# Scatters of edge records moved from a linear stage into the pass before it, in a four-layer graph network

## What was changed

In the source pass each of the 110 groups now sends 3 columns of target records, 330 in all instead of 300. With the 12 ahead of it and 37 in each of the two linear stages after it, all 416 are then sent, so the third linear stage sends none. Its load of the records is issued by SyncE behind the stage's weight loads instead of by GpSimd behind the last sends. GpSimd's constants there are as before.

```diff
--- before.py
+++ after.py
@@ -36,7 +36,7 @@
 D_SRC, D_DST, D_REL, D_LOC, D_W, D_TYPE, D_WORDS = 0, 1, 2, 3, 4, 5, 8
 
 S_LOC, S_W, S_IDX, S_WORDS = RBF, RBF + 1, RBF + 2, RBF + 4
-EARLY, BESIDE, LAST = 12, 300, 30
+EARLY, BESIDE = 12, 3
 CB = 5
 BANK = 512
 NBK = 4
@@ -584,9 +584,9 @@
                         pool.indirect_dma_start(msg[q][:, u, :], None, table,
                                                 bass.IndirectOffsetOnAxis(ap=rec_i[q][:, u, S_IDX:S_IDX + 1], axis=0))\
                             .then_inc(gathered[q], 16)
-                    for j in range(EARLY + n * BESIDE // groups, EARLY + (n + 1) * BESIDE // groups):
+                    for j in range(EARLY + n * BESIDE, EARLY + (n + 1) * BESIDE):
                         send_target(pool, g, j, placed_d)
-                pool.wait_ge(placed_d, 16 * (EARLY + BESIDE))
+                pool.wait_ge(placed_d, 16 * (EARLY + groups * BESIDE))
 
             @block.tensor
             def _(pe):
@@ -2122,22 +2122,18 @@
 
 
 
-
-    def __init__(self, g, digits, by_node, begin):
-        self.g, self.digits, self.by_node, self.begin = g, digits, by_node, begin
+    def __init__(self, g, digits, by_node):
+        self.g, self.digits, self.by_node = g, digits, by_node
 
     def load(self, sp, loaded):
-        pass
+        g = self.g
+        sp.dma_start(g.edge_d[:, :, :].rearrange("p t w -> p (t w)"), g.rec_d).then_inc(loaded, 16)
 
     def finish(self, sp, loaded):
-        sp.wait_ge(loaded, 16 * (self.g.EC - self.begin) + 16)
+        sp.wait_ge(loaded, 16)
 
     def make(self, pool, loaded, made):
-        g, link, digits, by_node = self.g, chain(pool, made), self.digits[:, :], self.by_node
-        for j in range(self.begin, g.EC):
-            send_target(pool, g, j, loaded)
-        pool.wait_ge(loaded, 16 * (g.EC - self.begin))
-        pool.dma_start(g.edge_d[:, :, :].rearrange("p t w -> p (t w)"), g.rec_d).then_inc(loaded, 16)
+        link, digits, by_node = chain(pool, made), self.digits[:, :], self.by_node
         place, digit = (flat(self.g.sums)[:, k:k + 1] for k in range(2))
         link(pool.memset(digits, 0.0))
         link(pool.memset(by_node[:, :, :], 0.0))
@@ -2245,13 +2241,13 @@
             g.at_d = esb("at_d", [P, g.EC], I32)
             g.by_src.blk = esb("blk_s", [P, g.NT], I32)
             filter_by_source(core, g, h_table, sums)
-        sent, last = EARLY + BESIDE, g.EC - LAST
-        half = (sent + last) // 2
+        sent = EARLY + BESIDE * (g.NT // U)
+        half = (sent + g.EC) // 2
         with nc.sbuf_tensor("m", [P, g.NB, D], F32) as m:
             linear(core, g, [sums[:, :, 0:D]], [[w["L0_gnn_Wo1"]]], bias_at["bo1"], "ssp", dst=m,
                    side=Targets(g, sent, half))
             linear(core, g, [m[:, :, :]], [[w["L0_gnn_Wo2"]]], bias_at["bo2"], dst=g.x, plus=[(g.x, 2.0)], norm=(),
-                   side=Targets(g, half, last))
+                   side=Targets(g, half, g.EC))
 
 
         with nc.sbuf_tensor("score", [P, g.NT, H], F32) as score, \
@@ -2260,7 +2256,7 @@
                     nc.sbuf_tensor("digits", [P, WORDS], BF16) as digits, \
                     nc.sbuf_tensor("by_node", [P, H, WORDS], BF16) as by_node:
                 linear(core, g, [g.x[:, :, :]], [[w["L1_gnn_Wk"], w["L1_gnn_Wv"], w["L1_gnn_Wq"]]],
-                       tables=[kv_table], side=Digits(g, digits, by_node, last), cut_into=q_parts)
+                       tables=[kv_table], side=Digits(g, digits, by_node), cut_into=q_parts)
                 score_pass(core, g, sums, q_parts, kv_table, score, type_hot, digits[:, :], by_node)
             value_pass(core, g, sums, score, type_hot)
         big = [sb(f"big{n}", [P, g.NB, D]) for n in range(2)]
```

## The program it belongs to

```python
def layer0(x, rbf, w, src, dst):                      # filter convolution
    h = x @ W_in2f
    Wij = (ssp(rbf @ Wf1 + bf1) @ Wf2 + bf2) * w
    m = segment_sum(h[dst] * Wij, src, n)
    return x + ssp(m @ Wo1 + bo1) @ Wo2 + bo2
...
x = layernorm(x + layer0(...))
# second layer: Q, K, V of the new x, then edge scores gathered by src, grouped by dst
K, V, Q = x @ Wk, x @ Wv, x @ Wq
score = einsum('ehd,ehd->eh', K[src], Q[dst]) / sqrt(32) + w
```

## Where the time went without the edit

| | |
|---|---|
| median of 3 runs | 6593.91 us (6592.03 to 6596.57) |
| the profiled execution | 6596.57 us, span 6594.8 us |
| busy share | PE 64%, DVE 47%, ACT 28%, POOL 68% |
| target sends, L376 | 416, mean 988 ns, issued from 682.7 to 1858.9 us |
| gathers of the source pass, L584 | 440, mean 1078 ns |

### Its profile

One profiled execution on the slowest core, in us unless ns is written; L12 is line 12 of the kernel. 1 busy time (PEld: TensorE's weight loads), 2 busy tenths in 40 slices (PEclk: granted clock), 3 DMA queues, 4 the chain that ended last, 5 costly groups with the idle time before them and its releaser, 6 DMA issues. The chain is left out here.

```text
span 6594.8 us, 75926 instructions
## 1 busy us (share of the span) xinstructions
PE 4219.8 (64%) x20428; PEld 2957.2 (45%) x20491; DVE 3130.8 (47%) x6389; ACT 1818.7 (28%) x4089; POOL 4481.3 (68%) x4303
## 2 busy tenths in 40 slices
PE   3000788888876666577697555455578867886554
PEld 2000566666544544366595333333344445554333
DVE  9500455555458888866645322232234444442223
ACT  1000566666435555366373000000000000000000
POOL 3777777777668888455421777677677757776775
PEclk6555899999889899799898677766778889987786
DMA  3111222222146666455201555555566644444333
GB/s 86 45 53 53 70 74 75 75 75 74 23 149 211 211 212 213 131 144 148 63 1 64 162 161 163 152 161 163 145 187 199 206 134 148 147 149 103 102 99 94
DMA packets 450732, 812.01 MB, mean 123 GB/s; under 512 B 144428, under 2 KB 300041, under 8 KB 443916
## 3 DMA queue, kind: packets, MB, share of 16 engines
q0 software_dynamic: 209808, 566.12, 30.4%
q1 hardware_dynamic: 240636, 242.29, 11.6%
HBM read 650.48 MB, written 157.63 MB: 123 GB/s over the span
## 5 line engine op out<-in xcount | busy, mean ns | idle before, releaser
L1455 POOL DMA_INDIRECT p_rows<-table,idx_s x1320 | 1285.4, 974 | 574.3 <-issue 377.0
L1500 PE MATMUL p_psA<-p_rows,p_hot 128*128 128x256 bf16 (+1 forms) x4840 | 928.5, 358 | 722.6 <-DMA p_rows<-table,idx_s 534.3
L1500 PEld LDWEIGHTS p_psA<-p_rows,p_hot 128*128 128x128 bf16 (+1 forms) x4840 | 636.1, 137 | 987.9 <-issue 840.2
L570 POOL DMA_INDIRECT rec_s<-p_rec_out,p_row_s x416 | 455.7, 1095 | 223.1 <-issue 126.2
L584 POOL DMA_INDIRECT p_space<-h_table,p_space x440 | 474.2, 1078 | 134.1 <-issue 134.1
L1455 POOL DMA_INDIRECT p_rows<-rel_table,edge_d x440 | 430.7, 979 | 178.9 <-issue 130.1
L1275 POOL DMA_INDIRECT p_rows<-rel_table,edge_d x440 | 437.0, 993 | 161.4 <-issue 133.2
L654 PE MATMUL p_psW<-p_wf,p_upto 128*128 128x256 f32 x1760 | 461.7, 421 | 118.2 <-DVE p_upto L803 117.4
L1739 POOL DMA_INDIRECT p_kg<-kv_table,edge_d x440 | 424.5, 965 | 146.4 <-issue 111.0
L376 POOL DMA_INDIRECT rec_d<-edge_d,norm x416 | 410.9, 988 | 158.3 <-issue 125.9
L1876 DVE TENSOR_REDUCE sums<-p_psM 128x8 f32<-128x1024 f32 x440 | 516.9, 1215 | 2.1 <-PE p_psM L1802 1.8
(11 more groups left out here) (342 smaller groups left out, 8803.2 us busy)
## 6 DMA issues: line engine op xcount, KB each, us to landing
v_sorted<-p_kg SPq DMA_DIRECT2D x110, 512.0 KB, 4.2
p_val<-v_sorted SPq DMA_DIRECT2D x110, 512.0 KB, 3.7
rel_table<-p_o SPq DMA_DIRECT2D x50, 1024.0 KB
p_rows<-table,idx_s POOLq DMA_INDIRECT x1320, 3.1
p_space<-rec_s SPq DMA_DIRECT2D x110, 136.0 KB, 2.1
p_rows<-rel_table,edge_d POOLq DMA_INDIRECT x880, 2.8
p_rec_out<-edge_attr SPq DMA_DIRECT2D x103, 128.0 KB, 2.3
table<-p_o SPq DMA_DIRECT2D x50, 192.0 KB
```

The source lines that it names most:

```text
L570: pool.indirect_dma_start(g.rec_s_rows, bass.IndirectOffsetOnAxis(ap=row_s[:, n * U + u:n * U + u + 1], axis=0), rec_out[q][:, u, :], None ...
L1455: pool.indirect_dma_start(rows[q][:, u, :], None, table, bass.IndirectOffsetOnAxis(ap=idx(n * U + u), axis=0))\
L1500: step = pe.matmul(psA[:, bass.ds(at[u], D)], hot[q][:, u, :], rows[q][:, u, c * D:(c + 1) * D], start=False, stop=(c == terms - 1), skip_ ...
```

## Timing with the edit

The edit cost 0.66% of the run time.

| | before | after |
|---|---|---|
| median | 6593.8 us (6592.03 to 6596.57) | 6638.99 us (6635.18 to 6648.09) |
| ratio, 95% interval | | 1.0066, 1.0051 to 1.0081 |
| the profiled execution's span | 6594.8 us | 6644.0 us |
| first gather of the source pass | 698.1 us | 696.1 us |
| last gather of the source pass | 1689.9 us | 1725.3 us |

The kernel became 0.66% slower, 45 us by the medians. At the start of the first linear stage the kernel after is already 39.5 us behind, and at the start of the score pass still 39.2 us: the three linear stages give nothing back. From the first gather to the last the source pass grew from 991.8 to 1029.2 us, which is 37.4 us; from the last gather to the next stage from 12.7 to 16.8 us, another 4.1 us (the pass began 2 us earlier in this execution).

What follows compares the result with a forecast made beforehand. It took the source pass to be bound by GpSimd's own issuing. From 6593.9 us it added 38.9 for 30 sends, took off 0 for the third linear stage and added 1 for the record load: 6634 us, between 6625 and 6643.

Steps and rivals of the forecast that it cites:

- the sum: Whole kernel: 6593.9 + 38.9 for the source pass - 0 for the third linear stage + 1 for the record load = 6634 us.
- The source pass is bound by GpSimd's issuing, so 30 sends more lengthen it in full: Source pass: GpSimd waits only for the issue gap; 30 more sends at 1.295 us each add 38.9 us.
- The sends had been free where they were: Third linear stage: removing 30 sends gains 0 us, since GpSimd stood idle for 28.86 us at its end.
- The record load beside the weight loads costs 0 to 5 us: Third linear stage's start: the 1760 KB load beside weights TensorE waits for costs 0 to 5 us, mostly 1.
- The strongest way to no loss: Source pass: landing of gathers in their buffer ring paces it, extra sends are absorbed, about 6594 us; chance of same 0.04.

## Afterwards

### Why the prediction was right, and what its sum lacked

The prediction put 6634 us, between 6625 and 6643, with 0.94 for slower. The median was 6638.99 us, and 6635.85 us in a second set of runs. The loss has one main cause: in the source pass GpSimd issues without a pause and the other engines wait for its gathers, so 30 sends more made this pass about 37 us longer, and where they were taken from they had cost nothing. The size came out close partly by luck: the pass grew by 1.5 us less than the sum had, and its end, which the sum left as it was, by 2.9 to 4.1 us more. The prediction's points:

1. *The source pass is bound by GpSimd's issuing, so 30 sends more lengthen it in full.* Right, and this is the main cause of the loss. From the first gather to the last the pass took 991.8 us before and 1029.2 us after, 37.4 us more for 30 sends, where the prediction had 38.9; two further executions with 330 sends took 1027.2 and 1028.5 us, two with 300 took 992.0 and 991.3 us. In the pass GpSimd had no wait but the gap of 0.3 us ahead of each issue. Three runs bear it out. With the 30 sends left out altogether, and their records with them, the kernel took 6596.2 us, that is 1.0002 of the kernel before (0.9993 to 1.0012). With 18 sends taken out of the pass of the kernel before and put into the third linear stage, it took 6570.9 us, 21.7 us less than the kernel before. With a memset of 1.18 us in place of each of the 30 sends, the pass took 1028.7 us and the kernel 6633.0 us beside 6598.7 us, so what counts is GpSimd's time and not the transfer. The Trainium skill says in "Perfetto Trace Analysis", section "DMA Instruction — SWDGE (GPSIMD)", that the profile's end of such an instruction is the end of descriptor generation and not of the data's move. The traces fit this: a send is shown for 0.99 us on average, and its data landed 2.1 us after its issue.

2. *The sends had been free where they were.* Right. In the third linear stage GpSimd was idle for 28.86 us at its end; with the sends gone it was idle for 71.92 us, and the stage was no shorter (85.9 us before, 86.6 us after). The three linear stages together took 203.8 us before and 203.5 us after.

3. *The record load beside the weight loads costs 0 to 5 us.* The range held. Where the change puts the load, behind the last weight load, no cost can be seen: TensorE began 5.6 us after the first weight load was issued before the change (1820.5 to 1826.1 us) and 5.7 us after it with the change (1858.9 to 1864.6 us), and with the load there and the 30 sends left out the stage took 85.6 us. The place matters, though. With the sends moved and the load left to GpSimd, the load went out 0.5 us behind the first weight load and ahead of the last; TensorE then began after 10.3 us, and the stage took 90.7 instead of 86.7 us. In the whole kernel this was within the spread (6637.3 us, and 6635.9 us for the kernel after).

4. *What the sum lacked.* It counted the pass by its issues and took the end of the stage as unchanged. From the last gather to the start of the next stage it was 12.7 us before and 16.8 us in all three kernels with 330 sends that were profiled, 4.1 us more, of which 3.6 us are GpSimd's drain (the instruction at the end of its part of the block) outlasting VectorE's: the drain took 8.89 us instead of 4.15 us. (In another execution with 300 sends this end took 13.9 us, so 2.9 to 4.1 us more.) The sum of what the first two traces show is 37.4 + 4.1 = 41.5 us, and over three executions of either kind 38 to 42 us; it stands against 45.2 us between the first medians and 43.2 us between the second (ratio 1.0066, 1.0052 to 1.0079, which is 34 to 52 us). The rest lies within the spread of the stages behind: from the score pass on, eight executions with and without the change took 4685.0 to 4698.5 us.

5. *The strongest way to no loss, a pass paced by the landing of gathers with sends filling gaps,* did not hold. Taking 18 sends out would have changed nothing by it, and made the kernel 0.33% faster. VectorE's long wait for gathered rows, 278.2 us of 700, was not a slow transfer: a gather landed 2.8 us (median) after its issue before and after the change, and GpSimd had issued the gathers late.

Why the drain took twice as long stays open. It was 8.89 us in each of the three kernels with 330 sends in the pass, 4.07 us with 282, 4.15 us with 300, and 4.15 us with 300 and 30 memsets. So it is not the length of the pass. Nor is it a fixed price for each send: in each of the first two linear stages, with 37 sends, GpSimd's drain took 3.07 us before and after. Whether it follows the number of sends or how they are spread over the groups was not tried.

### What to carry over

Side work is worth its place only where its engine waits: read for each stage what ends that engine's idle time, and put the work where the stage ends with another engine. Here 1.2 us (21.7 / 18) to 1.5 us (45.2 / 30) of every send showed in the kernel's time while GpSimd bound the stage, and nothing in the third linear stage, where GpSimd waited for the others, so the useful direction was the opposite of the change (18 sends the other way gave 21.7 us). A wait of VectorE "for a DMA" says nothing of transfer speed before the issuing engine has been looked at: here that engine never waited, and it was the one that bound. And when work ahead of a transfer is taken away, the transfer moves too: the record load left with GpSimd went out 40 us earlier in its stage, among the weights that TensorE waited for, and cost the stage 4 us.

### What the runs showed of the hardware

GpSimd's drain at the end of a block is no small constant: at the end of the source pass it took 4.15 us with 300 sends in the pass and 8.89 us with 330, the same to within 0.01 us in four and three executions profiled. It is not among the busy instructions of the page and shows only as the other engines' wait at the next barrier, so an engine whose last busy instruction ended 10 us ago (1730.1 us, with the next stage released at 1740.3 us) can still be the one that holds the stage.
